# Top-64 attention on one core: four counts instead of three, and the first guess's square root moved to VectorE

## What was changed

A fourth count per head is added. On ScalarE the counts 0 and 1 stay where they were, count 2 comes ahead of the exponentials, and the last count behind them. On VectorE the window searches are split 3, 2 and 2 instead of 4 and 3, the third guess comes between the second and third part, and a last guess, a damped step, stands where the third one stood. The square root for the first guess is no longer a ScalarE function: VectorE halves the exponent with a shift and an addition and makes a Newton step (root + variance / root, which is twice the root; the tables are halved for it).

```diff
@@ -55,7 +56,10 @@
 
 FIRST = 1
 LATER = ST - FIRST
-COUNTS = 3
+COUNTS = 4
+LAST = COUNTS - 1
+DAMPED = 0.7
+ROOT0 = 0x1FBD1DF5
 WINDOW = 16
 AIM = TOPK - WINDOW / 2 - 0.5
 SAMPLE = 2 * P
...
@@ -713,8 +716,6 @@
                     if j >= 2:
                         take_some(j - 2, range(ST // 2))
                     if j < HEADS:
-                        act.wait_ge(var_ready, per_head(b, j) + 1)
-                        nc.scalar.activation(spread[:, LT], mean_var[:, LT, 1], ACT.Sqrt).then_inc(spread_ready, 1)
                         count(j, 0)
                     if j >= 2:
                         take_some(j - 2, range(ST // 2, ST - 2))
...
@@ -727,10 +728,12 @@
                         take_v(j // GH)
                     if j > GH and j % GH == 1:
                         take_o1(j // GH - 1)
+                    if j < HEADS:
+                        count(j, 2)
                     if 1 <= j <= HEADS:
                         exponentials1(j - 1)
                     if j < HEADS:
-                        count(j, 2)
+                        count(j, LAST)
 
                 act.wait_ge(ln_step, (2 * b + 1) * (2 * ST + 2) + 2 * ST + 1)
                 nc.scalar.activation(std[:, :], var[:, :], ACT.Sqrt).then_inc(ln_std, 1)
...
@@ -967,9 +970,20 @@
                         nc.vector.bn_aggr(mean_var[:, i, :], moments[:, i, :]).then_inc(vec_step, 1)
                         done = step()
                     dve.wait_ge(vec_step, done)
-                    dve.sem_inc(var_ready, 1)
-
-                    dve.wait_ge(spread_ready, per_head(b, j) + 1)
+                    nc.vector.tensor_scalar(root[:, LT].bitcast(I32), mean_var[:, LT, 1].bitcast(I32), 1, None,
+                                            ALU.logical_shift_right).then_inc(vec_step, 1)
+                    dve.wait_ge(vec_step, step())
+                    nc.vector.tensor_scalar(root[:, LT].bitcast(I32), root[:, LT].bitcast(I32), ROOT0, None,
+                                            ALU.add).then_inc(vec_step, 1)
+                    dve.wait_ge(vec_step, step())
+                    nc.vector.reciprocal(spread[:, LT], root[:, LT]).then_inc(vec_step, 1)
+                    dve.wait_ge(vec_step, step())
+                    nc.vector.tensor_tensor(spread[:, LT], spread[:, LT], mean_var[:, LT, 1],
+                                            ALU.mult).then_inc(vec_step, 1)
+                    dve.wait_ge(vec_step, step())
+                    nc.vector.tensor_tensor(spread[:, LT], spread[:, LT], root[:, LT],
+                                            ALU.add).then_inc(vec_step, 1)
+                    dve.wait_ge(vec_step, step())
                     nc.vector.tensor_tensor(offset[:, LT], spread[:, LT], quantile[:, LT],
                                             ALU.mult).then_inc(vec_step, 1)
                     at = step()
...
@@ -1019,18 +1033,30 @@
                     dve.wait_ge(vec_step, step())
                     nc.vector.tensor_scalar(change[:, 2, LT], change[:, 4, LT], 0.0, 1.0, ALU.max,
                                             ALU.min).then_inc(vec_step, 1)
-                    nc.vector.tensor_tensor(change[:, 3, LT], excess[:, p, 1, LT], slope[:, p, LT],
+                    dve.wait_ge(vec_step, step())
+                    nc.vector.tensor_tensor(change[:, 3, LT], change[:, 2, LT], slope[:, p, LT],
                                             ALU.mult).then_inc(vec_step, 1)
-                    step()
-                    dve.wait_ge(vec_step, step())
-                    nc.vector.tensor_tensor(change[:, 5, LT], change[:, 2, LT], change[:, 3, LT],
+                    dve.wait_ge(vec_step, step())
+                    nc.vector.tensor_tensor(change[:, 5, LT], change[:, 3, LT], excess[:, p, 1, LT],
                                             ALU.mult).then_inc(vec_step, 1)
                     dve.wait_ge(vec_step, step())
                     dve.wait_ge(guess_ready, b * (HEADS * COUNTS) + (j * COUNTS + 2))
                     nc.vector.tensor_tensor(guess[:, p, 2, LT], guess[:, p, 1, LT], change[:, 5, LT],
                                             ALU.subtract).then_inc(guess_ready, 1)
+
+
+                def last_guess(j):
+                    p = j % 2
+                    count_excess(j, LAST)
+                    nc.vector.scalar_tensor_tensor(out=change[:, 4, LT], in0=excess[:, p, LAST - 1, LT], scalar=DAMPED,
+                                                   in1=change[:, 3, LT], op0=ALU.mult,
+                                                   op1=ALU.mult).then_inc(vec_step, 1)
+                    dve.wait_ge(vec_step, step())
+                    dve.wait_ge(guess_ready, b * (HEADS * COUNTS) + (j * COUNTS + LAST))
+                    nc.vector.tensor_tensor(guess[:, p, LAST, LT], guess[:, p, LAST - 1, LT], change[:, 4, LT],
+                                            ALU.subtract).then_inc(guess_ready, 1)
                     dve.wait_ge(guess_ready, b * (HEADS * COUNTS) + (j * COUNTS + COUNTS))
-                    nc.vector.tensor_scalar(limit[:, p, LT], guess[:, p, 2, LT], -1.0, None,
+                    nc.vector.tensor_scalar(limit[:, p, LT], guess[:, p, LAST, LT], -1.0, None,
                                             ALU.mult).then_inc(limit_ready, 1)
 
 
...
@@ -1140,7 +1166,7 @@
                     if j < HEADS:
                         first_guess(j)
                     if j >= 1:
-                        for i in range(FIRST, FIRST + 4):
+                        for i in range(FIRST, FIRST + 3):
                             take_window(j - 1, i)
                     if j < HEADS:
                         if j % GH == 0:
...
@@ -1164,7 +1195,7 @@
                             take_moments(1, i)
                         first_tile(1)
                     if j < HEADS:
-                        third_guess(j)
+                        last_guess(j)
                     if j >= 1:
                         search_again(j - 1)
                         dve.wait_ge(vec_step, thr_at)
...
@@ -1287,7 +1318,7 @@
         low, high = np.where(above, quantile, low), np.where(above, high, quantile)
     density = np.exp(-quantile ** 2 / 2) / math.sqrt(2 * math.pi)
     columns = np.repeat(np.arange(1, ST + 1)[:, None] * P, P, 1)
-    tables = [np.where(later, quantile, 0), np.where(later, 1 / (n * density), 0), columns / 2 - AIM, TOPK - columns / 2,
+    tables = [np.where(later, quantile / 2, 0), np.where(later, 0.5 / (n * density), 0), columns / 2 - AIM, TOPK - columns / 2,
               np.ones((1, P)), np.tile(np.arange(1, WINDOW + 1), LATER)[:, None] * np.ones((1, P))]
     search = np.concatenate(tables).T.astype(f32)
 
```

More of the change, by code:

```diff
@@ L16 @@
 F32 = mybir.dt.float32
+I32 = mybir.dt.int32
 BF16 = mybir.dt.bfloat16
@@ L154, in build @@
         spread = sb("spread", [P, ST])
+        root = sb("root", [P, ST])
         offset = sb("offset", [P, ST])
@@ L158, in build @@
         signs = sb("signs", [P, 2, COUNTS, ST])
-        excess = sb("excess", [P, 2, 2, ST])
+        excess = sb("excess", [P, 2, COUNTS - 1, ST])
         change = sb("change", [P, 6, ST])
@@ L254, in build @@
         redo_step = sem("redo_step")
-        var_ready = sem("var_ready")
-        spread_ready = sem("spread_ready")
         guess_ready = sem("guess_ready")
@@ L1050, in choose @@
                     dve.wait_ge(signs_done, b * (HEADS * SIGNS) + (j * SIGNS + SIGNS + SIGNS0))
-                    nc.vector.scalar_tensor_tensor(out=rank[:, LT], in0=signs[:, p, 2, LT], scalar=-0.5,
+                    nc.vector.scalar_tensor_tensor(out=rank[:, LT], in0=signs[:, p, LAST, LT], scalar=-0.5,
                                                    in1=rank0[:, LT], op0=ALU.mult, op1=ALU.add).then_inc(vec_step, 1)
@@ L1058, in choose @@
                     dve.wait_ge(guess_ready, b * (HEADS * COUNTS) + (j * COUNTS + COUNTS))
-                    nc.vector.tensor_tensor(below[:, LT], window[:, :, 0], guess[:, p, 2, LT],
+                    nc.vector.tensor_tensor(below[:, LT], window[:, :, 0], guess[:, p, LAST, LT],
                                             ALU.add).then_inc(vec_step, 1)
@@ L1151, in _ @@
                     if j >= 1:
-                        for i in range(FIRST + 4, ST):
+                        for i in range(FIRST + 3, FIRST + 5):
                             take_window(j - 1, i)
@@ L1155, in _ @@
                         rotate(g, range(2, 4))
+                    if j < HEADS:
+                        third_guess(j)
+                    if j >= 1:
+                        for i in range(FIRST + 5, ST):
+                            take_window(j - 1, i)
                     if j > GH and j % GH == 1:
```

## What the kernel has to compute

```python
scores = jnp.einsum('bhqd,bhkd->bhqk', q, k) / np.sqrt(DHEAD)      # 16 heads, 1024 x 1024, DHEAD 64
scores = jnp.where(causal_mask[None, None], NEG_INF, scores)
topk_vals, _ = jax.lax.top_k(scores, TOP_K)                         # TOP_K 64
threshold = topk_vals[..., -1:]
scores = jnp.where(scores < threshold, NEG_INF, scores)
weights = jax.nn.softmax(scores, axis=-1)
out = jnp.einsum('bhqk,bhkd->bhqd', weights, v)
```

## Where the time went without the edit

| | before |
|---|---|
| time, median of 3 runs | 11557.14 us (11544.97 to 11558.74) |
| profiled execution: time, span | 11560.34 us, 11558.5 us |
| TensorE (PE) busy | 8017.3 us, 69% |
| VectorE (DVE) busy | 7781.3 us, 67% |
| ScalarE (ACT) busy | 5817.6 us, 50% |
| GpSimd (POOL) busy | 4091.5 us, 35% |
| granted TensorE clock, mean | 0.655 |

### One profiled run, no edit

How to read it: one execution, slowest core, us unless ns; L and a number is a source line. 1 busy time by engine, 2 the same in 40 slices (tenths; PEclk the granted TensorE clock), 3 DMA queues, 4 the chain that set the end, 5 groups by cost and what they waited for, 6 DMA issues and landing times. The chain is left out here.

```text
span 11558.5 us, 124008 instructions
## 1 busy us (share of the span) xinstructions
PE 8017.3 (69%) x30080; PEld 4803.4 (42%) x30080; DVE 7781.3 (67%) x19690; ACT 5817.6 (50%) x12144; POOL 4091.5 (35%) x2317
## 2 busy tenths in 40 slices
PE   5776767676766766677667766676676777666776
PEld 3445235452344523445234452354423545234452
DVE  5777667766677666776667766667666776666766
ACT  3445645456444564445634546454463544644456
POOL 3544044440444404444034440443404444043440
PEclk6555866568665586556866668666585665855658
DMA  0000100001000010000100001000010000100001
GB/s 21 5 5 2 59 15 5 5 2 70 4 5 5 2 70 4 5 5 2 70 4 5 5 2 70 4 5 5 2 59 15 5 5 2 66 8 5 5 2 62
DMA packets 99777, 199.46 MB, mean 17 GB/s; under 512 B 7568, under 2 KB 24336, under 8 KB 98832
## 3 DMA queue, kind: packets, MB, share of 16 engines
q1 hardware_dynamic: 98832, 189.50, 4.6%
HBM read 113.98 MB, written 75.50 MB: 16 GB/s over the span
## 5 line engine op out<-in xcount | busy, mean ns | idle before, releaser
L831 POOL TENSOR_SCALAR big<-big,limit 128x256 f32<-128x256 f32 (+6 forms) x896 | 2323.7, 2593 | 3056.6 <-DVE limit L1033 3056.6
L446 PE MATMUL banks<-kT,qT 64*128 64x512 f32 (+3 forms) x3072 | 2317.7, 889 | 929.0 <-DVE big L929 795.6
L664 ACT ACTIVATE sign<-big,guess 128x256 bf16<-128x256 f32 (+6 forms) x2688 | 2185.9, 815 | 933.5 <-DVE guess L1030 605.2
L682 ACT ACTIVATE probT<-banks 128x512 f32<-128x512 f32 (+3 forms) x1536 | 749.1, 488 | 2268.1 <-PE banks L466 2211.0
L477 PE MATMUL banks<-v,probT 128*128 128x64 f32 x9216 | 1810.0, 372 | 60.0 <-ACTq L686 59.5
L466 PE MATMUL banks<-ident,big 128*128 128x128 f32 x4608 | 1052.7, 385 | 1147.8 <-ACT probT L682 1028.1
L477 PEld LDWEIGHTS banks<-v,probT 128*128 128x128 f32 x9216 | 1795.0, 293 | 108.2 <-ACTq L686 91.5
L446 PEld LDWEIGHTS banks<-kT,qT 64*128 64x128 f32 x3072 | 839.6, 312 | 1592.0 <-DVE big L929 819.2
L834 POOL TENSOR_TENSOR big<-big 128x256 f32<-128x256 f32 (+6 forms) x896 | 1407.1, 1570 | 74.8
L1217 DVE TENSOR_REDUCE nmax<-banks 128x1 f32<-128x1024 f32 x1024 | 1215.6, 1215 | 296.1 <-PE banks L574 288.9
L466 PEld LDWEIGHTS banks<-ident,big 128*128 128x128 f32 x4608 | 836.8, 215 | 1210.3 <-ACT probT L682 1060.1
(11 more groups left out here) (123 smaller groups left out, 8307.4 us busy)
## 6 DMA issues: line engine op xcount, KB each, us to landing
q_stack<-big SPq DMA_DIRECT2D x128, 256.0 KB, 2.6
k_stack<-big SPq DMA_DIRECT2D x128, 256.0 KB, 3.0
big<-q_stack SPq DMA_DIRECT2D x128, 256.0 KB
big<-k_stack SPq DMA_DIRECT2D x128, 256.0 KB
w<-in_w SPq DMA_DIRECT2D x32, 832.0 KB, 4.6
x_in<-in_x SPq DMA_DIRECT2D x8, 1024.0 KB, 7.2
wo<-in_wo SPq DMA_DIRECT2D x32, 256.0 KB, 2.7
out<-acc SPq DMA_DIRECT2D x8, 1024.0 KB, 5.4
```

Of the source, the lines that this page charges most:

```text
L446: nc.tensor.matmul(score[s_slot(*use)][:, a:e], qT[lo:lo + DH, h // 2, i * P:(i + 1) * P], kT[lo:lo + DH, a:e], start=True, stop=(e < n))
L664: nc.scalar.activation(sign[:, n % 2, 0:(i + 1) * P], xs(j, i), ACT.Sign, bias=guess[:, j % 2, m, i:i + 1], accum_out=signs[:, j % 2, m, i ...
L682: nc.scalar.activation(probT[:, i % 2, 4 * u:4 * u + m, :], turn[t_slot(*use)][:, 0:m * P].rearrange("p (j q) -> p j q", q=P), ACT.Copy).t ...
L831: nc.gpsimd.tensor_scalar(tile(rest, i), xs(j, i), limit[:, j % 2, i:i + 1], REMOVED, ALU.is_gt, ALU.mult).then_inc(over_ready, 1)
```

## Timing with the edit

Slower: a run takes 1.3% more time than it did.

| | before | after |
|---|---|---|
| time, median of 4 runs | 11551.06 us (11539.03 to 11558.74) | 11706.40 us (11683.77 to 11713.28) |
| ratio after / before | | 1.0132, 95% interval 1.0114 to 1.0150 |
| profiled execution: time, span | 11560.34 us, 11558.5 us | 11708.48 us, 11706.7 us |
| repeated tiles | 24 | 6 |
| granted TensorE clock, mean | 0.655 | 0.653 |

A forecast was written before the change was run, and what follows sets the result against it. The prediction took the chain of ScalarE's copies, exponentials and VectorE's probability start to set head length: +670 us for heads, -370 for fewer repeats, +300, about +265 after slack, so 11,820 us, 8 in 10 between 11,620 and 11,980.

The forecast's parts named there:

- the repeats cost 18 us each: Repeated threshold searches: 24 tiles at 18 us, all on the chain, 430 us; a better last guess removes say 370 us.
- the probabilities begin 10.4 us behind the copies instead of 1.8: First attention, each head: count 5.7 us, VectorE's last guess 0.8 and flag reading 3.9 precede the first probability.
- the nine ordinary heads of sixteen: First attention heads without new values or output projection holding them: net about +7.7 us each.
- all heads together were to cost 670 us: Net lengthening of the first attention's heads: some 84 us per sample, 670 us for eight samples.
- 35 us that were taken off for slack: Slack that a few heads will have: lowers the sum from +300 us to about +265 us.
- The 1.8 us before: Kernel before: the probabilities begin 1.8 us behind the copies, with a 1.28 us table load before the first exponential.
- The reading of the flag was taken as 3.9 us: VectorE reading the flag of found thresholds: 3.9 us from the cast to the first probability.
- three heads with new values (4, 8 and 12): First attention, the three heads that follow new values: net about +5.5 us each.
- three held by the output projection (5, 9 and 13): First attention, the three heads held by the output projection: net about -2 us each.
- the square root saves 0.9 us of the 1.9: Square root moved to VectorE: saves about 0.9 of the 1.9 us VectorE waited per head; both table loads go.

## Review

### Why the prediction was right, and which of its terms were off

The prediction was 11,820 us (11,620 to 11,980), slower; measured were 11,706 us. The direction and the main reason were right: a fourth count lengthens every head whose exponentials wait for it, by more than the repeats that it saves. The balance, from the ratios of the runs to the kernel before, each times 11,555 us: the repeated searches cost 463 us before (with their branch never taken the kernel took 0.9599 of its time); with the square root on VectorE besides it took 0.9538, 70 us less; with the fourth count and all that was moved for it too, 1.0021, 558 us more; and six repeats are left, at 128 us (1.0132 - 1.0021). The sum, -463 - 70 + 558 + 128 = +153 us, comes out by the way it is formed, and is no test of its terms.

**The main cause.** Two things make up most of the 558 us that the fourth count and its moves cost, and a run isolated each. The first is the count's 5.7 us on ScalarE between the copies and the exponentials: with that count replaced by one short operation the kernel took 296 us less, nearly all of it in other heads than 3, 7 and 11. The second is the place of a rotation: with the rotation of the next group's queries put back behind the window searches it took 201 us less, all of it in heads 3, 7 and 11 by the sum of the heads. The two were measured one at a time; if they add, some 60 us are left for the last guess and the rest, which no run isolated. The first part overlaps with a third thing: with the flags of found thresholds read ahead of the last guess, so that the reading does not wait for the count, the kernel took 136 us less.

**Predicted: the repeats cost 18 us each, and most of 24 go, 370 us.** Near: 19 us each, 18 of 24 gone, 333 us by the medians with and without repeats.

**Predicted: the probabilities begin 10.4 us behind the copies instead of 1.8, in the nine ordinary heads of sixteen about 7.7 us more for each.** This term was too large in sum: all heads together were to cost 670 us and cost 479. The saving of the repeats, 37 us too high, and 35 us that were taken off for slack worked the other way, so that the total was off by 119 us (265 forecast, 146 by these runs) and not by 191. Three steps of the term were off.

- The 1.8 us before held only where the exponentials ended last. In head 6 it was 4.0 us from copy to probability: VectorE cannot read the flag of the head before TensorE has made it, behind its last products, and cast to probability took 3.8 us. That time was paid before the change as well; the prediction counted it as new. So the table load in front of the exponentials was mostly hidden there. (The 3.9 us that the prediction used is the idle time in front of the probability; from the start of the cast it is 4.1 us in the rows that it read.)
- The reading of the flag was taken as 3.9 us in all heads. It takes 1.6 us in some: after the change in seven rounds of sixteen (those of heads 1, 2 and 7 to 10, and the last), before in four (heads 1 to 3 and the last; 1.9 us in one of them, where the exponentials end last). In sum over all rounds of the kernels without repeats it fell from 430 to 371 us, so some 60 us of the 191 by which the heads were cheaper than predicted are this shift, which nobody planned: luck. In heads 2 and 10 the change cost 6.4 and 4.1 us, in heads 6 and 14 8.1 and 8.4.
- Heads 1, 3, 7 and 11 were counted as ordinary. Head 1 did not change (60.0 and 59.9 us). Heads 3, 7 and 11 cost 8.3, 3.9 and 4.7 us, near the forecast in the first, but not for its reason: with the third count taken out they stayed at 78.1, 75.7 and 77.9 us. Before the change VectorE did all seven window searches, then waited for TensorE's projection, rotated it and went on; the change put the rotation ahead of the third guess and of the last two searches, so that 7 us of searching moved out of a wait to behind it. The diff shows this move, and the prediction did not look at what that rotation waits for.

**Predicted: three heads with new values (4, 8 and 12) 5.5 us more, three held by the output projection (5, 9 and 13) 2 us less.** Measured 6.0, 2.2 and 4.0 us more, 4.1 on average; and +0.1, -3.4 and 0.0. Only head 9 of the second three got shorter, and 2.3 us of its 3.4 are the reading of the flag, which became short there; the 2.2 us of head 8 are low for the same reason.

**Predicted: the square root saves 0.9 us of the 1.9 that VectorE waited per head.** That was not borne out. With the square root alone moved the kernel took 70 us less, but in the same two traces the readings of the flag took 63 us less in sum, because other heads had the short one. What is left, 7 us in 128 heads, is less than the two times can tell apart: 0.1 to 1.8 us were won in heads whose first root operation, a shift, took 0.17 us, and 0.6 to 1.3 us lost in those where it took 2.05 us (the last section). This does not touch the 558 us: the readings sum to 367 us with the square root alone and 371 us with the fourth count.

The Trainium skill, page "ScalarE: Activation LUTs", section "What ACT_TABLE_LOAD costs", gives 1283 ns for the load and about 1380 ns for a drain with it, 2.66 us for a switch. The load is 1.28 us here. The drain does not show: in head 6 before, the copy ended at 1903.26, the load started at 1903.28 and the exponentials at 1904.57, 1.3 us in all. The measurement decides for this kernel.

### What to carry to other kernels

An operation put into a chain costs its length only in the rounds in which nothing else ends later. Here a count of 5.7 us between copies and exponentials cost 4.6 to 4.9 us in the ordinary heads and nothing in heads 3 and 11, 296 us in 128 heads. When a sequence is split to make room for a new step, look at every wait between the parts: work that filled a wait must stay ahead of it; moving one rotation back was worth 201 us. And price what stands before the change by what ends last in the row, not by the shortest visible path: taking 224 table loads of 1.28 us off an engine that another one outlasts, for five small operations on the other, won next to nothing. Last, before a difference of some tens of us between two programs is put down to the edit, compare the stretches that the edit did not touch: 63 of 70 us lay in one of them here.

### What the runs showed of the hardware that was not expected

**Reading the flag and branching over the repeated search takes 1.6 or 3.9 us, by head.** It is the same code in each of the sixteen rounds, its body never entered in the kernels without repeats. The short rounds are the same in all eight samples, but not in all programs: those of heads 1 to 3 and the last one in the kernel before; 1, 2, 7 to 10 and the last in the changed kernel, and also with its third count out and with its rotation late; 1, 2 and 11 to 15 with the square root alone. The branch itself does not differ so much; its line in the kernel after (duration ns, least, median and most):

```profile
L1110 DVEq COMPARE_BRANCH  x128: 55/72/76, 145.6 to 11392.0; - x128
```

The 2.3 us more lie right behind it: in the kernel before without repeats, VectorE's next instruction starts 0.56 to 0.62 us after the branch's start in the short rounds and 2.8 to 3.3 us after it in the long ones. The Trainium skill, page "Runtime: NRT & Kernel Launch", section "Instruction fetch mechanics", says that a taken branch whose target is not in the current window of two pages forces a fetch of the target page before execution goes on. Dependence on where a head lies in the program agrees with that; no run here moved the code alone, so it is not shown.

**A small operation of VectorE can take as long as GpSimd's.** The shift that begins the square root took 0.17 to 0.20 us in 68 heads and 2.04 to 2.07 us in the other 60. Timeline of all engines in the kernel after, head 4 of the second sample:

```profile
1756.98 2.34 POOL L837 TENSOR_TENSOR big<-big 128x1024 f32<-128x1024 f32 x1
1757.30 2.05 DVE L973 TENSOR_SCALAR root<-mean_var 128x7 int32<-128x7 int32 x1
...
1759.38 0.17 DVE L976 TENSOR_SCALAR root<-root 128x7 int32<-128x7 int32 x1
```

It ends at 1759.35, where GpSimd's addition over 1024 columns ends (1759.32). All 60 long shifts look like this: they start 0.30 to 0.33 us after such an addition and end 0.02 to 0.03 us behind it. None of the 68 short ones starts beside an addition. But 55 of the short ones start while GpSimd's other operation is under way, 0.6 us or more before its end, and do not wait for it (head 2 of the second sample, GpSimd and VectorE, two timelines):

```profile
1618.66 3.71 POOL L834 TENSOR_SCALAR big<-big,limit 128x1024 f32<-128x1024 f32 x1
```

```profile
1620.52 0.17 DVE L973 TENSOR_SCALAR root<-mean_var 128x7 int32<-128x7 int32 x1
```

The Trainium skill, page "SBUF — State Buffer", section "SBUF: two separate sides", says that VectorE in a 2-port mode and GpSimd lock one shared pair of ports against each other for a whole instruction. The 60 long shifts agree with it; the 55 beside GpSimd's TENSOR_SCALAR do not, if the shift runs in such a mode, which the trace does not say. For this kernel the measurement decides: the shift waits for GpSimd's addition, not for its TENSOR_SCALAR. The 135.0 us of this line over 128 heads, against 0.17 us each, are 113 us of such waiting. With the square root alone the line took 114.3 us, 92 us of waiting, and the heads in which it waited are those that, the reading of the flags apart, got longer. That is where most of the expected gain of the square root can have gone; no run kept GpSimd's addition away from the shift.
